# Filler matmuls, a three-term fp32r down projection for six expert pairs, and one dt * A product on POOL in a fused attention, selective-scan and mixture-of-experts kernel

**Trace summary.** The page is one execution under the profiler, slowest core; times in us unless marked ns, Lnnn a source line. Parts: engine busy times, 40 slices in busy tenths (PEclk is TensorE's granted clock), DMA queues, the critical chain, the costliest instruction groups (busy, mean ns, idle before and its releaser), DMA issues. The chain is left out here.

```text
span 171.5 us, 2628 instructions
## 1 busy us (share of the span) xinstructions
PE 157.0 (92%) x816; PEld 121.4 (71%) x816; DVE 122.4 (71%) x234; ACT 104.1 (61%) x286; POOL 80.7 (47%) x67
## 2 busy tenths in 40 slices
PE   6999998999798959996669899999999999999993
PEld 6536765743687838975446577778868999989982
DVE  4437854457988999699628989999975679863520
ACT  2032501139999962547967989996387587782430
POOL 3300214080014756757341389997757945753200
PEclk9999999999969996999999999999999999999999
DMA  4999999501999999920077000000000000000000
GB/s 147 384 359 365 393 392 348 178 0 67 308 398 383 377 385 378 381 92 4 4 211 278 0 4 0 6 0 0 0 4 0 0 0 31 6 0 0 0 6 31
DMA packets 14928, 25.37 MB, mean 148 GB/s; under 512 B 1217, under 2 KB 10177, under 8 KB 14914
## 3 DMA queue, kind: packets, MB, share of 16 engines
q1 hardware_dynamic: 14914, 25.20, 41.7%
HBM read 24.90 MB, written 0.29 MB: 147 GB/s over the span
## 5 line engine op out<-in xcount | busy, mean ns | idle before, releaser
L649 ACT ACTIVATE dA<-dt_sb,negA_sb 128x127 f32<-128x127 f32 x128 | 38.8, 399 | 0.4 <-POOL dt_sb L458 0.4
L1044 DVE TENSOR_TENSOR_SCAN st<-dA,work 128x1024 f32<-128x1024 f32 x16 | 36.5, 2280 | 1.6 <-ACT dA L649 1.1
L474 POOL TENSOR_TENSOR st<-st,bc 128x1024 f32<-128x1024 f32 x7 | 16.5, 2356 | 20.1 <-DVE work L1032 17.6
L1627 PE MATMUL acc_ps<-big,ffn_buf 128*128 128x256 f32 (+1 forms) x100 | 24.2, 381 | 0.5 <-ACT ffn_buf L706 0.5
L1601 PE MATMUL work<-big,xT_sb 128*128 128x352 f32 x72 | 22.9, 461 | 0.0
L483 POOL TENSOR_TENSOR w_lo<-big,w_hi 128x704 fp32r<-128x704 f32 x9 | 16.6, 1852 | 12.3 <-PE work L1596 6.2
L668 ACT ACTIVATE ffn_buf<-work,half_rate 128x176 f32<-128x176 f32 x36 | 14.6, 410 | 10.3 <-PE work L1596 9.1
L1627 PEld LDWEIGHTS acc_ps<-big,ffn_buf 128*128 128x128 f32 (+1 forms) x100 | 18.1, 190 | 3.1 <-ACT ffn_buf L706 1.0
L474 POOL TENSOR_TENSOR st<-st,probs 128x1024 f32<-128x1024 f32 x7 | 16.5, 2359 | 5.2 <-ACT bc L675 2.7
L1544 PE MATMUL work<-ident,st 128*128 128x128 f32 x128 | 16.6, 275 | 2.2 <-POOL st L474 1.9
L1544 PEld LDWEIGHTS work<-ident,st 128*128 128x128 f32 x128 | 14.4, 141 | 4.4 <-POOL st L474 2.3
(11 more groups left out here) (180 smaller groups left out, 281.4 us busy)
## 6 DMA issues: line engine op xcount, KB each, us to landing
big<-in_w SPq DMA_DIRECT2D x9, 704.0 KB, 10.2
big<-in_ctx_t SPq DMA_DIRECT2D x8, 512.0 KB, 7.7
big<-in_ctx_n SPq DMA_DIRECT2D x4, 1024.0 KB, 12.2
big<-in_w SPq DMA_DIRECT2D x6, 384.0 KB, 11.8
bc<-bc_rows SPq DMA_DIRECT2D x4, 512.0 KB, 6.0
probs<-bc_rows SPq DMA_DIRECT2D x4, 512.0 KB, 5.5
inw_sb<-in_in_w SPq DMA_DIRECT2D x1, 1024.0 KB, 8.9
big<-in_w SPq DMA_DIRECT2D x3, 256.0 KB, 8.5
```

What stands on the lines that cost most here:

```text
L474: g.tensor_tensor(flat, flat, bc_sb[b][:, lo:lo + NH * T], ALU.mult).then_inc(s["mulC_done"], 1)
L649: last = a.activation(dA[:, m % 4, n, 1:T], dt_sb[:, b, i, 1:T], ACT.Exp, scale=negA_sb[:, i, nn:nn + 1])
L1044: v.tensor_tensor_scan(st[:, m % 4].rearrange("p n t -> p (n t)"), dA[:, m % 4].rearrange("p n t -> p (n t)"), in_ps, 0.0, ALU.mult, ALU.a ...
L1627: last = t_.matmul(acc_ps[:, b * D:(b + 1) * D], hT[0:m, k % 2, q * P:(q + 1) * P], w2_sb(p)[0:m, q, :], start=(c == 0), stop=(c == ENDS[- ...
```

**Timings so far.**

| | before |
|---|---|
| median of 3 runs | 175.33 us (171.86 to 176.68) |
| profiled execution: time, span | 173.29 us, 171.5 us |
| PE, busy share of the span | 157.0 us, 92% |
| DVE | 122.4 us, 71% |
| ACT | 104.1 us, 61% |
| POOL | 80.7 us, 47% |
| mean granted TensorE clock | 0.98 of full speed |

**Computes.**

```python
x = x + xattn(layernorm(x), ctx_2048, mask)           # 128 queries, 2048 keys, D = 256
x = x + ssm(layernorm(x))                              # INTER = 512, NSTATE = 16
x = x + ffn(layernorm(x))                              # 16 experts (6 chosen) and one shared

# ssm
hidden, gate = split(x @ in_proj_w);  hs = silu(conv4(hidden) + conv_b)
dt, Bm, Cm = split(hs @ x_proj_w);    Bm, Cm, dt = rms(Bm), rms(Cm), rms(dt)
dt = softplus(dt @ dt_proj_w + dt_proj_b);  A = -exp(A_log)
dA = exp(dt[..., None] * A);  dBu = (dt * u)[..., None] * Bm[:, :, None, :]
s = dA_t * s + dBu_t                                   # 128 steps, 512 channels x 16 states
y = (sum_n s * C + u * D_param) * silu(gate) @ out_proj_w

# ffn, I = 176; the shared expert is two more of that width
for w13_e, w2_e, c_e in experts:
    g, u = split(x @ w13_e.T)
    out += c_e * ((silu(g) * u) @ w2_e.T)              # "gate_up", then "down"
```

**Patch.**

- `keep_warm(b)` makes two fp32 matmuls of the identity with itself into `tr_ps`, whose result nothing reads. It is called 18 times, so 36 matmuls, at the places shown.
- For sequence 1 and pairs 0 to 5 (16 chunks), each down product becomes three fp32r matmuls. ACT makes `w2_hi` (six copies of up to 128x768) and copies the transposes into `hT_hi`; POOL makes `w2_lo` and DVE `hT_lo`.
- The decays of half tile 1 are one product on POOL and one exponential in place of eight exponentials with a scale.
- Semaphores of the router's steps are merged into one, buffers are laid out anew, and calls are reordered in the programs of POOL, ACT, DVE and PE.

```diff
 
-        probs = sb("probs", [P, 2, KEYS])
+        with ExitStack() as probs_room:
+            probs = probs_room.enter_context(nc.sbuf_tensor("probs", [P, 2, KEYS], F32))
+
+
+        w2_hi = sb("w2_hi", [P, 2, 3, D], F32R)
+        w2_lo = sb("w2_lo", [P, 2, 3, D], F32R)
+        hT_hi = sb("hT_hi", [P, 2, 3 * P], F32R)
+        sb("probs_rest", [P, 2 * KEYS - 12 * D - 6 * P])
         p_sb = probs[:, 0, :]
         pT_sb = probs[:, 1, :].rearrange("p (c t) -> p c t", t=T)
...
+        SPLIT = 6
+
+        def chunk_parts(p):
+
+            n, rest = len(CHUNKS[p]), chunk_rows(CHUNKS[p][-1])
+            return [(0, n, P)] if rest == P else [(0, n - 1, P), (n - 1, n, rest)]
...
+            def dt_times_A():
+
+                pool.wait_ge(s["A_ready"], 1)
+                pool.wait_ge(s["dt_ready"], 1)
+                g.tensor_tensor(dA[:, 1, :, 1:T], dt_sb[:, 0, 0:1, 1:T].to_broadcast([P, NH, T - 1]),
+                                negA_sb[:, 0, NH:N].unsqueeze(2).to_broadcast([P, NH, T - 1]),
+                                ALU.mult).then_inc(s["dtA_ready"], 1)
+
...
+            def w2_low(p):
+
+                pool.wait_ge(s["w2_hi_ready"], p + 1)
+                for lo, hi, m in chunk_parts(p):
+                    last = g.tensor_tensor(w2_lo[0:m, p % 2, lo:hi, :], w2_sb(p)[0:m, lo:hi, :],
+                                           w2_hi[0:m, p % 2, lo:hi, :].bitcast(F32), ALU.subtract)
+                    last.then_inc(s["w2_lo_ready"], 1)
 
...
             rsqrt_rms(0, 0)
             rsqrt_rms(0, 1)
             make_taps(1)
+            dt_times_A()
             times_c(0)
             times_c(1)
             times_c(2)
...
             times_c(13)
             times_c(14)
             product(6)
+            product(7)
             low(0)
             low(1)
             rsqrt_var(2, 1)
-            product(7)
             product(8)
+            w2_low(0)
+            w2_low(1)
             low(2)
             low(3)
             low(4)
             low(5)
+            w2_low(2)
             low(6)
+            w2_low(3)
             low(7)
+            w2_low(4)
+            w2_low(5)
             low(8)
 
...
                     act.wait_ge(s["scan_done"], m - 3)
+                if m == 1:
+                    act.wait_ge(s["dtA_ready"], 1)
+                    a.activation(dA[:, 1, :, 1:T], dA[:, 1, :, 1:T], ACT.Exp).then_inc(s["dA_ready"], 1)
+                    return
...
-                n, rest = len(CHUNKS[p]), chunk_rows(CHUNKS[p][-1])
-                whole = n if rest == P else n - 1
-                last = a.copy(hT[:, k % 2, 0:whole * P], tr_ps[:, 0:whole * P])
-                if whole < n:
-                    last = a.copy(hT[0:rest, k % 2, whole * P:n * P], tr_ps[0:rest, whole * P:n * P])
+                for lo, hi, m in chunk_parts(p):
+                    last = a.copy((hT_hi if b and p < SPLIT else hT)[0:m, k % 2, lo * P:hi * P], tr_ps[0:m, lo * P:hi * P])
                 last.then_inc(s["hT_ready"], 1)
+
+            def w2_high(p):
+                act.wait_ge(ld_ffn[p], FFN_LOADS[p])
+                if p < 2:
+                    act.wait_ge(s["y_psum"], 4 * CT)
+                else:
+                    act.wait_ge(s["w2_done"], PAIRS + p - 1)
+                for lo, hi, m in chunk_parts(p):
+                    last = a.copy(w2_hi[0:m, p % 2, lo:hi, :], w2_sb(p)[0:m, lo:hi, :])
+                last.then_inc(s["w2_hi_ready"], 1)
 
...
             gate_tanh(0)
             softplus_exp(0)
             softplus_ln(0)
-            load_exp()
+            decay_rates()
             decays(0, 0, 0)
             softmax_exp(1, 0, 2)
             softmax_exp(1, 2, 4)
             pT_copy(1, 0)
+            pT_copy(1, 1)
             decays(0, 0, 1)
-            pT_copy(1, 1)
             pT_copy(1, 2)
             decays(0, 1, 0)
             pT_copy(1, 3)
...
+            def hT_low(p):
+
+                k = PAIRS + p
+                dve.wait_ge(s["hT_ready"], k + 1)
+                if p >= 2:
+                    dve.wait_ge(s["w2_done"], k - 1)
+                for lo, hi, m in chunk_parts(p):
+                    last = v.tensor_tensor(hT_lo[p % 2][0:m, lo * P:hi * P], tr_ps[0:m, lo * P:hi * P],
+                                           hT_hi[0:m, k % 2, lo * P:hi * P].bitcast(F32), ALU.subtract)
+                last.then_inc(s["hT_lo_ready"], 1)
+
...
             conv_half()
             silu_h(0, 0)
             silu_h(0, 1)
+            bank_max(1, 0)
             gate_sum(0)
             normed_dt(0)
+            normed_bc(0)
             dtT_copy(0)
-            normed_bc(0)
-            bank_max(1, 0)
+            bcT_copy(0)
             bank_max(1, 1)
-            bcT_copy(0)
             softplus_w(0)
-            negate_rates()
             softplus_rounding(0)
+            bank_max(1, 2)
             softplus_base(0)
             softplus_dt(0, 0)
-            bank_max(1, 2)
             softplus_dt(0, 1)
+            negate_rates()
+            softplus_dtu(0, 0)
             bank_max(1, 3)
             row_max(1)
-            softplus_dtu(0, 0)
+            inputs(0)
             softplus_dtu(0, 1)
-            inputs(0)
             recur(0)
+            inputs(1)
             attn_sums(1)
-            inputs(1)
             recur(1)
             inputs(2)
             recur(2)
...
             dtT_copy(1)
             normed_bc(1)
             recur(7)
+            bcT_copy(1)
+            times_c_last(0)
             softplus_w(1)
-            times_c_last(0)
             softplus_rounding(1)
+            gated(1)
             softplus_base(1)
-            gated(1)
-            bcT_copy(1)
             residual2(0)
             norm2(0)
+            inputs(8)
             route(0)
             twice_silu(0)
-            inputs(8)
             twice_silu(1)
             recur(8)
             twice_silu(2)
...
             inputs(14)
             recur(14)
             inputs(15)
+            recur(15)
             twice_silu(14)
-            recur(15)
             gated(2)
             times_c_last(1)
+            twice_silu(15)
             gated(3)
+            low(0)
+            twice_silu(16)
             residual2(1)
             norm2(1)
-            low(0)
-            twice_silu(15)
-            x_low()
-            twice_silu(16)
             low(1)
             twice_silu(17)
+            x_low()
             ffn_h(0)
+            low(2)
             route(1)
-            low(2)
             ffn_h(1)
+            hT_low(0)
             low(3)
+            ffn_h(2)
             finish(0)
-            ffn_h(2)
             low(4)
+            hT_low(1)
             ffn_h(3)
             low(5)
+            hT_low(2)
             ffn_h(4)
+            hT_low(3)
             low(6)
+            hT_low(4)
+            ffn_h(5)
             low(7)
-            ffn_h(5)
+            ffn_h(6)
+            hT_low(5)
             low(8)
-            ffn_h(6)
             ffn_h(7)
             ffn_h(8)
             finish(1)
...
                     t_.matmul(bank[:, 0:rhs.shape[-1]], ident[:, :], rhs, start=True, stop=True)
+
+            def keep_warm(b):
+
+                pe.wait_ge(s["dtT_ready"], b + 1)
+                for _ in range(2):
+                    t_.matmul(tr_ps[:, 0:P], ident[:, :], ident[:, :], start=True, stop=True)
 
             def xT(l, b):
                 pe.wait_ge(xn_ready, B * l + b + 1)
...
                     pe.wait_ge(s["dtT_ready"], B)
                 if k:
                     pe.wait_ge(s["hT_ready"], k)
+                if k > PAIRS:
+                    pe.wait_ge(s["hT_lo_ready"], min(k - PAIRS, SPLIT))
                 for q, c in enumerate(CHUNKS[p]):
...
                 elif p == 0:
                     pe.wait_ge(s["bcT_ready"], B)
+                if b and p < SPLIT:
+                    pe.wait_ge(s["w2_lo_ready"], sum(len(chunk_parts(q)) for q in range(p + 1)))
+                    pe.wait_ge(s["hT_lo_ready"], p + 1)
+                    for q, c in enumerate(CHUNKS[p]):
+                        m = chunk_rows(c)
+                        at = slice(q * P, (q + 1) * P)
+                        h_hi, h_lo = hT_hi[0:m, k % 2, at], hT_lo[p % 2][0:m, at]
+                        w_hi, w_lo = w2_hi[0:m, p % 2, q, :], w2_lo[0:m, p % 2, q, :]
+                        for n, (h_part, w_part) in enumerate(((h_hi, w_hi), (h_hi, w_lo), (h_lo, w_hi))):
+                            last = t_.matmul(acc_ps[:, b * D:(b + 1) * D], h_part, w_part, start=(c == 0 and n == 0),
+                                             stop=(c == ENDS[-1] - 1 and n == 2))
+                    last.then_inc(s["w2_done"], 1)
+                    return
                 for q, c in enumerate(CHUNKS[p]):
                     m = chunk_rows(c)
                     last = t_.matmul(acc_ps[:, b * D:(b + 1) * D], hT[0:m, k % 2, q * P:(q + 1) * P],
...
             scores(1, 3)
             pick_B()
             skip_D(0, 0)
```

(181 more changed lines are left out.)

33 lines of the change are left out of this document (16 added, 17 removed).

**Outcome.** The kernel now needs 2.2% more time.

| | before | after |
|---|---|---|
| median | 173.90 us (6 runs, 171.86 to 176.68) | 177.05 us (6 runs, 175.70 to 178.02) |
| profiled execution: time, span | 173.29 us, 171.5 us | 175.70 us, 173.9 us |
| PE busy | 157.0 us | 160.2 us |
| DVE busy | 122.4 us | 130.7 us |
| ACT busy | 104.1 us | 109.4 us |

The changed kernel is slower: the ratio to the kernel before is 1.0218, with a 95% interval of 1.0168 to 1.0268, so it is not settled whether the loss is over or under 2%.

What follows compares the result with a forecast made beforehand. DVE's recurrence was taken to bound the kernel up to about 125 us, PE from 130 us; 1.0 + 1.2 - 0.8 + 0.7 + 1.4 - 0.9 = 2.6 us, plus 1.4 us, off 175.33 us gave 171.3 us (range 168.3 to 174.8 us).

Steps and rivals of the forecast that it cites:

- The decays of the second half tile: DVE's second scan waits 1.08 us for ACT's eight exponentials; one exponential after a POOL product was to gain 1.0 us.
- The clock: PE half idle from 60 to 64 us, then at clock 0.62; fillers keeping the clock up were to gain 1.2 us.
- The fillers' visible price: 36 filler matmuls take 8 us of PE's in-order queue, of which 0.8 us was taken as visible loss.
- The further 1.4 us: Median before of 175.33 us against 173.29 us profiled, put down to clock drops; fillers making them rarer: 1.4 us gained.
- The earlier start of the feed-forward stage: Calls put forward on DVE (gating product, B and C copy) were to start the feed-forward stage about 0.7 us sooner.
- The down products: On PE, sixteen chunks at 0.36 us instead of 0.45 us save 1.4 us; POOL's added subtractions cost 0.9 us of waits.
- The way to the slower side: POOL's two early w2 subtractions (3.7 us) delay the third weight split; if PE waits fully and again later, about 179 us.

**Why the prediction was wrong.**

The main cause of the measured outcome is a pair of losses that the reordering made, one on ACT and one on DVE. Two exponential table loads, 1.28 us each, were put between tanh and decay calls where ACT sets the pace; and a small DVE product was put where it starts just behind a POOL product, and took 2.22 us instead of 0.16 us. With the two loads taken out the median fell from 177.05 to 175.67 us and the span from 173.9 to 172.4 us; with the softmax sums also put back ahead of `inputs(1)` they fell to 172.59 us and 170.9 us, 1% faster than the kernel before, which took 174.79 us beside it (ratio 0.9897, 0.9843 to 0.9950). So the two cost 3.0 us of span, more than the 2.4 us by which the changed kernel's span is longer.

I forecast 171.3 us, faster than before, with a range of 168.3 to 174.8 us; the kernel took 177.05 us and is slower. Three steps failed: the gain of 1.0 us from cheaper decays, which the order of DVE's calls took back; the 0.5 us net from the down products, which didn't come; and the feed-forward stage of sequence 0, which I put at nothing and which lost 3.1 us. The steps one by one:

- **The decays of the second half tile (1.0 us gained): the wait went, the gain didn't come.** ACT's part did shrink, from eight exponentials (2.45 us) to one of 1.06 us, and POOL's product took 1.88 us where I had estimated 2.7 us. But the second scan started 1.33 us later than before (53.09 against 51.76 us). I had read ACT as the one limit there and had not looked at what the reordering of DVE's calls did, where the softmax sums of sequence 1 now stand behind the second half tile's input product. POOL's product by C reads SBUF for 2.36 us; in the old order the softmax sums were done before it could start, in the new one the last of them, a product of two SBUF tensors, took 2.22 us and ended with POOL's. With the order put back (and without the late loads) it took 0.16 us, the second scan started 1.5 us sooner and the end came 1.5 us sooner; the scan then waited 0.20 us for ACT, and first to second scan took 4.55 us instead of the 4.96 us of the kernel before: the step itself is worth 0.4 us. The Trainium skill ("SBUF — State Buffer", in "Who interferes with whom") says that a DVE instruction with two SBUF inputs contends with a GpSimd instruction that reads SBUF, and that the issue order decides which one blocks. The trace agrees: 0.16 us ahead of POOL's product, 2.22 us behind its start.
- **The clock (1.2 us gained): right in mechanism, and near in size in the one trace.** Before, the granted clock was 0.62 from 64 to 68 us behind a half idle stretch, and DVE waited 1.45 us for a tanh. After, the clock was 1.00 and the wait was gone: from the second to the seventh scan took 20.1 us instead of 21.6 us. With no fillers, in a profiled run of 180.46 us, the clock was 0.60 and 0.55 from 64 to 72 us, the wait 2.40 us and the stretch between these scans 22.5 us, and a second drop to 0.57 at the start of the feed-forward stage cost 1.7 us more. But another run without fillers took 176.12 us, so what they give the end lies anywhere from 0 to 3 us.
- **The fillers' visible price (0.8 us): not measured apart.** No run without them was better than the changed kernel's best, so nothing points to them as the loss. The further 1.4 us that I took off because fillers should make long runs rarer had no row behind it, and wasn't there: with six runs the median before is 173.90 us and not 175.33 us, and the changed kernel's six runs still spread from 175.70 to 178.02 us.
- **The earlier start of the feed-forward stage (0.7 us gained): the sign was right.** The second residual of sequence 0 came 1.0 us sooner, the sum of all that stands ahead of it; from the seventh scan to it the kernel took 12.7 us instead of 13.5 us. With the late loads out and the softmax sums put back the residual came 1.9 us sooner (84.97 against 86.91 us). Part of it rests on the new order behind it: with the old order of the feed-forward stage the residual came 0.83 us sooner than before, but ACT was still busy with decays, and the next scan came no sooner.
- **The feed-forward stage of sequence 0: the term that was missing.** I counted nothing for ACT or for the new order there, though the full diff takes one `load_exp()` call out ahead of this stage and puts two into it (those lines are not among the ones shown). The stage took 46.6 us instead of 43.5 us, and 44.5 us without the loads. Put into the kernel before, the same two loads cost it 0.8% (0.4 to 1.2%), 1.4 us. The Trainium skill ("ScalarE: Activation LUTs", "What ACT_TABLE_LOAD costs") gives about 1283 ns for the load, and the trace agrees with 1.28 us; the page adds about 1380 ns of drain for a switch to a different set; here, where the set was already loaded, the chain shows 0.02 us ahead of the load and 0.01 us behind. Of the other 1.0 us, the traces put 0.6 us on one call: PE now runs a gate and up product of 1.35 us ahead of the last transposition that the residual of sequence 1 needs, which began 0.69 us after its input was ready instead of 0.06 us. No run moved that call alone. With the old order of the whole stage, and without the loads, the stage still took 44.5 us, but then the loss lay at its start, where ACT was busy with decays. The last 0.4 us stay open.
- **The down products (1.4 us gained, 0.9 us of waits): the best pace was right, the gain too large.** I had 0.45 us for a chunk before and 0.36 us after (0.16 us scaled to 256 columns, three times, is 0.35 us). A chunk went from 0.43 to 0.35 us in the best groups and to 0.38 us on the mean of the sixteen, so they saved about 0.9 us. But from the second residual of sequence 1 to the end took 41.4 us against 41.1 us before, and 41.2 us with all chunks back in fp32, so the split gave nothing. I had looked for the cost in POOL's queue, but POOL held PE for 0.22 us, once. PE waited 0.49 and 0.24 us more, each time until 0.2 us behind the end of a weight subtraction on DVE, whose nine took 12.8 us instead of 9.2 us while POOL had six more of its own. Some groups of six gate and up products took 1.13 to 1.20 us instead of 0.96 us, but there were such groups before as well (1.08 and 1.20 us). That POOL's extra work stretches DVE's subtractions fits the 10.2 us that they took without the split, but no run moved only that work, and how the 0.9 us were lost isn't shown in full.
- **The way to the slower side** that I named, POOL's queue holding PE back for 3.7 us or more, didn't happen; the slower side came by ACT's table loads and by the place of one small DVE product.

**What to carry to other kernels.**

Where a diff reorders calls, go through each engine's new order for two things before any gain is counted: a call that costs by itself without computing (here a table load of 1.28 us, on the path between dependent calls), and a small operation that now starts while another engine holds what both need. A tiny operation with a long duration in the timeline can be a wait that the waits view doesn't list; look for the operation of another engine that ends at the same time. The same goes for a group of products moved on the bounding engine: ask which work, whose input is ready, now stands behind it. And a cheaper product on the bounding engine needs work that prepares it, and this work can slow the engines that feed it: here the products saved 0.9 us and the end gained nothing.

**What the runs showed of the hardware.**

- A DVE product of two 128x1 tensors in SBUF took 0.16 us with POOL idle and 2.22 us when it began 0.16 us behind a POOL product over 128x1024; it ended within 0.02 us of POOL's. A DVE scan with one input in SBUF and one in PSUM took 2.27 to 2.29 us beside the same POOL product.
- A load of the table that ACT already held took the full 1.28 us, and two of them made one stage 2.1 us longer and the span 1.5 us.
- An fp32r product over 256 columns, with its own weights each time, was paced at 0.118 us at best (nine in 1.06 us), and one over 352 columns at 0.160 us (six in 0.96 us).
- One execution of the kernel before with two extra loads took 873.42 us with PE busy for 864.1 us, where its nine others took 173.74 to 179.83 us. DVE's busy time was the usual 122.9 us, but three fp32 chunks of a down product took 7.85 us instead of 1.30 us, six times as long, while the granted clock reads 1.00. What caused it is unknown.
